# A pairwise-interaction kernel: ten small loads per batch tile on another queue, and a new visit order

### What is the reference?

```python
def _attn_pool(x, mask, w_a, b_a, w_b):
    score = jnp.exp((x @ w_a + b_a) @ w_b)
    score = jnp.where(mask == 0, PAD, score)
    p = jax.nn.softmax(score, axis=1)
    return jnp.einsum('bne,bn->be', x, p[..., 0])
q1 = _attn_pool(x, mask, w1, b1, w2)          # x: [512, 50, 300], gathered
q2 = _attn_pool(x, mask, w3, b3, w4)
h = jnp.concatenate([q1, q2], axis=1) @ w5 + b5
f6 = h @ w6 + b6
g = (v @ v.T)[iu, ju]
cross = h[:, iu] * h[:, ju] * g
f7 = cross @ w7 + b7                           # w7: [44850, 300]
out8 = jnp.concatenate([f6, f7], axis=1) @ w8 + b8
z = jnp.einsum('bu,bku->bk', out8, label_embedding)   # [512, 200]
h = relu(concat([z, dense_ctx]) @ W_top1 + b_top1)
y = relu(h @ W_top2 + b_top2) @ W_top3
```

### Which lines change?

Four edits. (1) The ten small `last_load` transfers of each batch tile are issued from GpSimd, after its gathers, instead of from SyncE. (2) Batch tile 1 joins tile 0 at unit 40 instead of 44, and tile 3 joins tile 2 at unit 44 instead of 48; this makes 190 visits of the 194, still with 284 multiplications. An attention batch is placed every 11 slices instead of 13 from group 4 on, and SyncE sends h out and loads its first factors at earlier points. (3) One-tile visits during the attention have four slices scaled on ScalarE instead of three, and one slice of the five in the old form on VectorE. (4) ScalarE takes the finished sums of a batch tile (`chain`) before it scales the next w7 unit instead of after.

```diff
-JOIN, ALONE = 44, 48
+JOIN, ALONE = 40, 44
...
-            size = 9 if j < 2 * AHEAD else 13
+            size = 9 if j < 2 * AHEAD else 11
...
-    return 3 if u < WN and hi - lo == 1 and ENDS[v] <= BUSY else tiles_of(u)
+    return DG - 1 if u < WN and hi - lo == 1 and ENDS[v] <= BUSY else tiles_of(u)
...
-            def last_load(t):
-                for n in range(len(LAST)):
...
-                            sp.dma_start(to[:, m, :], src).then_inc(s_last, 16)
...
-                    if earlier < later(H_AT[t], 8) <= now:
+                    if earlier < later(H_AT[t], 5) <= now:
                         h_out(t)
-                    if earlier < later(H_AT[t], 12) <= now:
+                    if earlier < later(H_AT[t], 10) <= now:
                         sp.wait_ge(s_hp[t], 16)
                         sp.wait_ge(s_hw[t], 32)
                         first_plain(t, 0)
                         first_plain(t, 1)
                         first_left(t)
-                    if earlier < later(DONE[t - 1], 1) <= now:
-
-                        sp.wait_ge(s_cr, DONE[t - 1] + 1)
-                        last_load(t)
                 if earlier < later(H_AT[BT - 1], 16) <= now:
 
                     sp.wait_ge(s_ws, NB * GROUPS)
                     sp.wait_ge(s_hx, BT)
-                    last_load(0)
...
+            def last_load(t):
+                if t:
+                    pool.wait_ge(s_cr, DONE[t - 1] + 1)
+                pool.wait_ge(s_hp[t], 16)
+                pool.wait_ge(s_hw[t], 32)
+                for n in range(len(LAST)):
+                    for kind in range(2):
+                        to, rows, ks = last_buffers(n, kind)
+                        for m, k in enumerate(ks):
+                            step = LAST[n][k][1]
+                            if kind == 0:
+                                src = h_rows_from(LAST_ROW[n] + step, t, (1, RUN), (0, DG))
+                            else:
+                                src = h_rows_from(EDGE + step, t, (1, RIM), (1, ARC))
+                            pool.dma_start(to[:, m, :], src).then_inc(s_last, 16)
+
+            pool.wait_ge(s_ws, NB * GROUPS)
+            for t in range(BT):
+                last_load(t)
...
             for x in range(len(TILES)):
+                if x in CHAIN:
+                    chain(*CHAIN[x])
                 v, t = TILES[x]
                 if t == VISITS[v][1] and v + LEAD < len(VISITS):
                     scale(v + LEAD)
...
-                if x in CHAIN:
-                    chain(*CHAIN[x])
```

More of the change, by code:

```diff
@@ L473, in build, with h_rows_from @@
         TOPS = 7
+        def h_rows_from(row, t, *dims):
+            return bass.AP(h_rows.tensor, row * B + t * P, [[step * B, n] for step, n in dims] + [[1, P]])
         def last_buffers(n, kind):
@@ L500, in w7_load @@
                 sp.dma_start(raw[:, v % RAWS, :], a["w7"][VISITS[v][0]]).then_inc(s_raw[v % RAWS], 16)
-            def h_rows_from(row, t, *dims):
-                return bass.AP(h_rows.tensor, row * B + t * P, [[step * B, n] for step, n in dims] + [[1, P]])
             def second_load(f):
```

### Where does the old version spend its time?

How to read it: one execution, slowest core, us unless ns; L and a number is a source line. 1 busy time by engine, 2 the same in 40 slices (tenths; PEclk the granted TensorE clock), 3 DMA queues, 4 the chain that set the end, 5 groups by cost and what they waited for, 6 DMA issues and landing times.

```text
span 1102.4 us, 13371 instructions
## 1 busy us (share of the span) xinstructions
PE 923.1 (84%) x3698; PEld 684.4 (62%) x3698; DVE 716.3 (65%) x2686; ACT 583.9 (53%) x1607; POOL 295.9 (27%) x315
## 2 busy tenths in 40 slices
PE   1485989999999999689999999999998989983212
PEld 0254656777777777467777777777776666662212
DVE  4872997886966432159788633396874656769873
ACT  2633695667848323234444444454444677777543
POOL 7777747536440000000000000000000002324874
PEclk9687999999999999989999999999999999997555
DMA  8646988889755325899999965699899999998993
GB/s 260 220 116 170 362 291 296 301 302 331 238 180 170 121 99 165 331 361 421 414 416 385 388 257 166 207 404 364 322 348 344 414 412 408 413 392 351 424 428 143
DMA packets 95166, 334.36 MB, mean 303 GB/s; under 512 B 10746, under 2 KB 53124, under 8 KB 84852
## 3 DMA queue, kind: packets, MB, share of 16 engines
q1 hardware_dynamic: 84724, 302.45, 72.4%
q0 software_dynamic: 9600, 30.73, 9.0%
q10 hardware_dynamic: 768, 0.34, 0.1%
HBM read 332.53 MB, written 0.95 MB: 303 GB/s over the span
## 4 chain that ended last, share of the span: by engine, by line
PE 64%; DMA 16%; DVE 9%; POOL 5%; issue 3%; ACT 1%; SPq 1%; POOLq 0%; ACTq 0%; DVEq 0%
PE acc L1110 51%; PE xp L1068 8%; DMA raw<-in_w 8%; DMA stream<-in_lab 6%; POOL stream L650 4%; DVE room L695 3%; DVE stream L810 2%; DMA second<-h_rows 2%; PE xp L1089 1%; DVE cross L751 1%; DVE cross L754 1%; PE xp L1169 1%; SPq L540 1%; ACT raw L896 1%; PE acc L1125 0%
## 5 line engine op out<-in xcount | busy, mean ns | idle before, releaser
L1110 PE MATMUL acc<-raw,cross 128*128 128x300 f32 (+1 forms) x2840 | 742.2, 421 | 38.7 <-DVE cross L754 20.0
L1110 PEld LDWEIGHTS acc<-raw,cross 128*128 128x128 f32 (+1 forms) x2840 | 541.0, 192 | 226.4 <-DVE cross L754 27.3
L896 ACT ACTIVATE raw<-raw,g 128x300 f32<-128x300 f32 (+1 forms) x882 | 400.1, 532 | 285.5 <-DMA raw<-in_w 280.7
L751 DVE TENSOR_TENSOR cross<-first,second 128x640 f32<-128x640 f32 (+1 forms) x276 | 216.5, 804 | 192.3 <-PE acc L1110 105.9
L661 POOL TENSOR_TENSOR stream<-stream,o 128x300 f32<-128x300 f32 x66 | 57.9, 907 | 654.5 <-DMA stream<-in_lab 649.3
L650 POOL DMA_INDIRECT stream<-in_pair,idx x200 | 202.9, 1014 | 113.7 <-issue 59.4
L810 DVE CUSTOM_DVE_ANT_0 stream<-stream,xp 128x300 f32<-128x300 f32 x494 | 195.0, 462 | 10.1 <-DMA stream<-in_lab 9.8
L695 DVE SCALAR_TENSOR_TENSOR room<-stream,wsc 128x300 f32<-128x300 f32 x400 | 165.9, 472 | 14.8 <-DMA stream<-in_pair,idx 14.8
L1068 PE MATMUL xp<-stream,early 128*128 128x301 f32 x400 | 110.1, 426 | 10.5 <-DVE early L727 10.5
L842 ACT ACTIVATE xp<-stream 128x300 f32<-128x300 f32 x200 | 84.2, 421 | 42.4 <-DMA stream<-in_pair,idx 37.3
L1068 PEld LDWEIGHTS xp<-stream,early 128*128 128x128 f32 x400 | 77.6, 195 | 38.1 <-DVE early L727 12.1
(11 more groups left out here) (84 smaller groups left out, 303.9 us busy)
## 6 DMA issues: line engine op xcount, KB each, us to landing
raw<-in_w SPq DMA_DIRECT2D x194, 750.0 KB, 7.1
stream<-in_lab SPq DMA_DIRECT2D x56, 1500.0 KB, 11.3
early<-in_lab SPq DMA_DIRECT2D x9, 1500.0 KB, 12.6
spare<-in_lab SPq DMA_DIRECT2D x9, 1500.0 KB, 14.2
second<-h_rows SPq DMA_DIRECT2D x44, 256.0 KB
second<-h_rows SPq DMA_DIRECT2D x50, 128.0 KB
raw<-in_lab SPq DMA_DIRECT2D x4, 1500.0 KB, 27.4
stream<-in_pair,idx POOLq DMA_INDIRECT x200, 4.8
```

The lines of the kernel that those rows point to most:

```text
L751: ins = dve.tensor_tensor(cross[:, x % CR, 0:n, :], first[:, t, DG * s:DG * s + n, :], other.unsqueeze(1).broadcast_to([P, n, P]), ALU.mult)
L896: act.activation(tile, tile, ACT.Copy, scale=g[0:rows_of(u, k), DG * u + k:DG * u + k + 1])\
L1110: ins = pe.matmul(acc[:, t, 0:E], cross[0:rows, x % CR, k, :], raw[0:rows, v % RAWS, k * E:(k + 1) * E], start=False, stop=x == DONE[t] an ...
```

### How fast was the old version?

| | |
|---|---|
| median of 3 runs | 1109.64 us |
| profiled execution | 1104.44 us, span 1102.4 us |
| TensorE busy | 923.1 us (84%) |
| VectorE busy | 716.3 us (65%) |
| ScalarE busy | 583.9 us (53%) |
| GpSimd busy | 295.9 us (27%) |
| DMA | 334.36 MB, mean 303 GB/s |
| granted TensorE clock, mean | 0.935 |

### Did it help?

The kernel now needs 0.99% less time.

The kernel after takes 1098.71 us (median of 4 runs, 1098.08 to 1100.02), the kernel before beside it 1110.23 us (1108.11 to 1110.91): ratio 0.9901, 95% interval 0.9883 to 0.9919. It is about 11 us faster, half of what was forecast.

A forecast was written before the change was run, and what follows sets the result against it. The prediction took most of the kernel as bound by TensorE, with gains only where it idles. Its terms, -16 - 8 + 2 - 1 = -23 us, gave 1086.6 us; predicted 1086 us, range 1073 to 1099.

The forecast's parts named there:

- The stall at 440 to 486 us: At 440 to 486 us, SyncE's small-load issuing delays w7 loads; removing it saves 12.9 us idle plus about 3 us clock.
- The slack from the earlier end of attention: Before tile 0's last units: attention ends about eight multiplications earlier, units come four later, giving small loads some 18 multiplications' slack.
- The late stage: Late, DMA-busy part: four visits fewer save 3.0 MB, 7.7 us, and label chunks come up to two earlier; -8 us.
- ScalarE's extra scaling: Attention stage, 106 to 196 us: ScalarE gets 0.53 us more scaling per one-tile visit; +2 us.
- The sums first: ScalarE taking finished sums before the next scaling, no place named: worth perhaps 1 us.
- The small loads on GpSimd: At 440 to 486 us, small loads issued by GpSimd hold up nothing; counted within the 16 us gain there.
- The way to the slower side: Groups 4 to 7: denser attention idles TensorE about 44 us over 44 multiplications, ending about 1138 us; slower 0.06.

### Why the prediction had the direction right and the size wrong

The main cause of the measured gain is the edit that was forecast at 1 us: ScalarE takes a batch tile's finished sums before it scales the next w7 unit. Made alone on the kernel before, it took 1102.7 us against 1108.7 (ratio 0.9944, 0.9926 to 0.9961), 6 us, and TensorE's idle time between 452 and 502 us fell from 12.9 to 7.0 us. Moving the small loads to GpSimd adds about 0.4% once the sums go first. The visit order adds nothing on balance: by the traces it saves 7 to 10 us late in the kernel and loses about as much by its middle.

**The stall at 440 to 486 us, -16 us: the step that failed.** The prediction read 7.7 us of SyncE issuing small loads, and a wait of 16.85 us for a w7 load behind it, as cause and effect, and expected both to go: 12.9 us of idle TensorE and 3 us of clock. With the small loads moved alone the wait was 17.15 us, TensorE still idled 12.9 us between 452 and 502 us and the kernel was slower (ratio 1.0048); with all four edits the wait was 21.67 us and TensorE idled 10.3 us. What makes the w7 loads late is label chunks asked for faster than DMA can bring them. From the end of attention on, each visit asks for a w7 unit of 750 KB and a label chunk of 1500 KB, and every second one for up to 256 KB of factors, about 2.4 MB a visit; a visit of two multiplications lasts 5.05 us, so that is about 480 GB/s. With DMA saturated, the kernel before moved 404 GB/s (the window's last figure):

```profile
486.00:640.00 154.00, 154.00 (x611) 116.24 (x610) 122.12 (x445) 69.81 (x154) 0.00 (x0) 1.00 1.00 404
```

Both kernels ask so at eight visits or more in a row, the kernel before with two one-tile visits of half that length among them. With a label chunk at every second visit the demand is about 330 GB/s. When the first eight label chunks were asked for so in the kernel after, TensorE's idle time between 452 and 502 us fell from 10.3 to 0.6 us and the kernel's time by about 11.7 us (ratio to the kernel before 0.9796 instead of 0.9901). In the kernel before the same edit only halved the idle time (13.2 to 6.1 us between 432 and 502 us); with the small loads on GpSimd and the sums first beside it, 0.6 us was left. So the label requests are not all of it. The order of ScalarE's work is the other part: it turned a late w7 load into a wait of TensorE for the sums, and the sums first took 5.9 us off the idle time by themselves. Of SyncE's issuing no run shows a part in this stall. That an issue stands just ahead of a wait on the chain did not show that the one caused the other.

**The slack from the earlier end of attention: right, but unused.** Attention does end eight multiplications earlier. But the label requests start at a fixed distance from the end of attention, so they start earlier too, at 423.93 us instead of 447.55; DMA is then busy all the time from 425 us on (share 1.02 at 408 GB/s between 425 and 452 us, against 0.59 at 173 GB/s before), and the crowding is there again. With tile 0's end four multiplications later, the first label is used 23 multiplications after the first request instead of 11. That room is real: the slow label requests gave 0.9796 with the new order and only 0.9909 with the old one, where they ended in a burst of chunks at 512 us.

**The late stage, -8 us: about right, and lost again ahead of it.** Four visits fewer are there (334.36 to 331.32 MB), and one label chunk fewer, 30 instead of 31, is left behind the last multiplication. From the last products of batch tile 0 to the end the kernel before took 624.2 us and the kernel after 604.4; four multiplications moved across that point are 10.1 us of it, and 9.7 us are saved, 4.6 us of them behind the last `cross` product (111.3 and 106.7 us to the end). With the visit order alone 6.7 us were saved there. But there the last products of batch tile 0 also started 10.6 us later than the four added multiplications account for, about half of it before 452 us (TensorE had done 924 matmuls of the multiplications by then, against 945, and ten take 2.53 us) and half in the stall. So the order alone gave a ratio of 0.9999 (0.9984 to 1.0014), and leaving it out of the full kernel 0.9894, as good as with it. The forecast had the late gain right and missed what the same edit loses earlier. These places are read from one profiled execution of each kernel. Two other kernels with the new order, one with the small loads back on SyncE and one with the slow label requests, both took 604.8 us for the same part.

**ScalarE's extra scaling, +2 us: about nothing.** ScalarE is busy 67.5 us instead of 59.4 between 106 and 196 us and TensorE 77.9 instead of 80.0. But the profiled kernels that lack this edit have TensorE busy 75.8 to 80.0 us there, and those that have it 76.6 to 81.4, so the difference is not the edit's. With and without it the sums-first kernel gave ratios of 0.9936 and 0.9944, within their intervals.

**The sums first, -1 us: mis-sized, -6 us.** The prediction named no row for it. The scaling that the copy passes is five instructions and 2.3 us, but what the copy stood behind is also that scaling's wait for a w7 load. A copy of 0.40 us then held up TensorE, which takes its instructions in order, for 10.9 us at batch tile 0. In the kernel with only this edit the longest such wait is 4.6 us, and all of them together 5.1 instead of 14.3.

**The small loads on GpSimd: worth something for another reason.** Moved alone they cost 0.5%, with TensorE's waits for the copies of the sums at 22.6 us instead of 14.3. Where the sums go first the move pays: the ratio goes from 0.9936 to 0.9894 with the old visit order, and from 0.9942 to 0.9901 with the new one. The second set of ten, issued while DMA is saturated, holds SyncE for 19.5 us where the first takes 7.9, and w7 loads are not asked for in that time; from GpSimd the ten take 6.9 us and SyncE goes on. That this is where the 0.4% comes from is argued and not shown: the late w7 load behind it cost TensorE 1.3 us. The Trainium skill says, in "DMA: Bandwidth & Descriptors", section "Issuing engines are not separate DMA queues", that issuing from several engines saves only the time on the sequencer, "which is usually small relative to the DMA itself". The first half agrees with the run in which the small loads were moved alone: DMA moved 379 GB/s between 452 and 486 us, against 373 before, and no time was won. The second does not hold here: the issuing took 19.5 us, and ten loads of 60 to 62.5 KB are 0.63 MB, by estimate 1.6 us at the 404 GB/s above.

**The way to the slower side did not come.** It was that attention every 11 slices would make TensorE idle some 44 us. Between 196 and 392 us TensorE was busy 194.5 of 196 us in the kernel after and 195.95 before.

Three things stay open. Why the small loads on GpSimd cost 0.5% when the sums come last was only seen as longer waits for the sums, at 700 us too, and no run separates it. By what path they gain 0.4% when the sums go first is shown for about 1 us only. And the single shares (0.56% and about 0.4%) add up to the measured gain only within their intervals.

### What carries over to other kernels?

A short copy that frees another engine belongs ahead of any instruction that can wait for a DMA in the same in-order queue; price it by that wait and not by the instruction it passes. Before an idle stretch is put down to the queue that issues, divide the bytes asked for per step by the step's time and compare with the rate of a saturated stretch. Judge an edit with a gain in one stage and a loss in another by both, since the total can hide them. Slack made by moving work earlier is worth something only if the requests behind it are spread over it.

### What did the runs show of the hardware?

- Ten small loads took SyncE 7.9 us to issue at 439.65 us and 19.4 us at 462.86 us, in the same kernel, where label and w7 loads had been asked for just ahead of the second set. GpSimd issued its ten in 6.88 us at 466.26 us, in the kernel after.
- The idle stretches cost more than their length. In the kernel after, TensorE idled in steps until 485 us; ten matmuls then took 4.99 us instead of 2.53, half speed, the lower of the two levels (1.2 of 2.4 GHz), and the mean granted clock from 486 to 502 us is 0.85. With the label requests spread the clock stayed 1.00.
- A DMA share of 1.00 is not one rate: it stood beside 349 GB/s where the small loads ran among the others (452 to 486 us, kernel after with label chunks at every second visit), 404 GB/s in the kernel before (486 to 640 us) and, at 1.02, 424 GB/s behind the label burst.
